# Attention scores from two fp32r parts in the two row halves of the array, instead of three bf16 parts over all rows

## The edit

Queries and keys are split into two fp32r parts (high, low). A head's rows are now 48 (three products) with one or two rows for a constant, a mask or the shift, 50 or 51 in all. Even heads lie in rows 0 to 63 and odd heads in rows 64 to 114 of the same stack, eight pairs of heads instead of sixteen heads; a pair's two products go to two PSUM banks, one per head, and both banks have to be free before the pair starts. Scratch writes are fp32. The ScalarE copies of the middle part and the GpSimd subtractions of the low part are gone; the shift has two parts instead of three.

```diff
-        stack = [sb(f"stack{i}", [P, 2, H, T], BF16) for i in range(2)]
+        stack = [sb(f"stack{i}", [P, 2, PAIRS, T], F32R) for i in range(2)]
-        qp = sb("qp", [P, 3, FC, T], BF16)
+        qp = sb("qp", [P, 2, FC, T], F32R)
...
+FIRST_SHIFT, FIRST_PART, END_SHIFT = 14, 16, 114
+HEAD_ROWS = ((slice(0, 64), slice(64, END_SHIFT)), (slice(0, 64), slice(64, END_SHIFT + 1)))
...
@@ SyncE: 14 loads of constant rows at the start, and the scratch
+            for i in range(2):
+                sp.dma_start(bass.AP(scr[i].tensor, 0, [[(Q_ROWS - 2) * PAIRS * T, 2], [T, 2 * PAIRS], [1, T]]),
+                             rows[0:2, None, :].to_broadcast([2, 2 * PAIRS, T]).bitcast(F32)).then_inc(stack_consts, 16)
+                for side, first, end, at in ((qst, 0, 1, 64), (qst, 1, 16, 1), (qst, END_SHIFT, END_SHIFT + 1, 64),
+                                             (kst, 0, 1, 0), (kst, 1, 16, 65), (kst, PARTS_END, END_SHIFT, 64)):
...
-            def write_parts(par, row, parts, written):
-                for c in range(FC):
-                    dst = bass.AP(scr[par].tensor, (6 * DH * c + row) * 8 * T,
-                                  [[T, P], [DH * 8 * T, 3], [1, T]])
-                    sp.dma_start(dst, parts[:, :, c, :]).then_inc(written, 16)
+            def write_q_high(par):
+                for c in range(FC):
+                    sp.dma_start(block_rows(par, 2 + 4 * DH * c, DH),
+                                 qp[:, 0, c, :].bitcast(F32)[:, None, :].to_broadcast([P, 2, T])).then_inc(q_written, 16)
+            def write_q_low(par):
+                sp.dma_start(block_rows(par, 2 + 2 * DH, DH), qp[:, 1, :, :].bitcast(F32)).then_inc(q_written, 16)
+            def write_k_high(par):
+                sp.dma_start(block_rows(par, Q_ROWS + DH, DH), kp[:, 0, :, :].bitcast(F32)).then_inc(k_written, 16)
+            def write_k_low(par):
+                sp.dma_start(block_rows(par, Q_ROWS, 3 * DH), kp[:, 1, :, :].bitcast(F32)).then_inc(k_written, 16)
...
@@ TensorE
             def scores_for_max(st, g):
+                short = layer == 1 and not st.full
+                if short and g % 2:
+                    return
...
+                after(pe, s1_free, UNITS * n + 2 * g)
+                if short:
+                    for i in range(2):
+                        for qh in range(TC):
+                            for c, r in enumerate(HEAD_ROWS[1]):
+                                at = P * (2 * i + qh)
+                                last = mm(s1ps[c][:, at:at + P], qst[par][r, g + i, P * qh:P * (qh + 1)],
+                                          kst[par][r, g + i, P:T], start=True, stop=True, skip_group_check=True)
...
                 for qh in range(TC):
-                    u = 2 * g + qh
-                    after(pe, s1_free, UNITS * n + u - 1)
-                    bank = s1ps[u % 2]
-                    for i in range(2):
-                        h = 2 * g + i
-                        last = mm(bank[:, T * i:T * (i + 1)], qst[par][0:PARTS, h, P * qh:P * (qh + 1)],
-                                  kst[par][0:PARTS, h, :], start=st.L["B1"] == 0, stop=True,
-                                  skip_group_check=True)
-                    last.then_inc(s1_full, 1)
+                    for c, r in enumerate(HEAD_ROWS[layer]):
+                        last = mm(s1ps[c][:, T * qh:T * (qh + 1)], qst[par][r, g, P * qh:P * (qh + 1)],
+                                  kst[par][r, g, :], start=layer == 0, stop=True, skip_group_check=True)
+                        if qh == TC - 1:
+                            last.then_inc(s1_full, 1)
 
             def scores(st, g):
+                if short and g % 2:
+                    return
+                after(pe, exp_done, UNITS * n + 2 * g)
+                if short:
+                    for i in range(2):
+                        for c, r in enumerate(HEAD_ROWS[1]):
+                            last = mm(s2ps[c][:, T * i:T * (i + 1)], kst[par][r, g + i, P:T], qst[par][r, g + i, :],
+                                      start=True, stop=True, skip_group_check=True)
...
+                for kh in range(TC):
+                    for c, r in enumerate(HEAD_ROWS[layer]):
+                        last = mm(s2ps[c][:, T * kh:T * (kh + 1)], kst[par][r, g, P * kh:P * (kh + 1)],
+                                  qst[par][r, g, :], start=layer == 0, stop=True, skip_group_check=True)
...
@@ VectorE, ScalarE, GpSimd
-            def qk_split(st, use, parts, hi_at, high, mid):
...
-                if st.L["A"] == 1:
-                    v.tensor_tensor(parts[:, 1, :, :].rearrange("p c t -> p (c t)"), bank[:, :], hi, ALU.subtract)\
-                     .then_inc(mid, 1)
-                v.tensor_tensor(flat(rest[:, :, :]), bank[:, :], hi, ALU.subtract).then_inc(free, 1)
+            def qk_split(st, use, parts, high):
+                bank, free = opened(st, use)
+                after(dve, high, st.n(2) + 1)
+                v.tensor_tensor(flat(parts[:, 1, :, :]), bank[:, :], flat(parts[:, 0, :, :]).bitcast(F32),
+                                ALU.subtract).then_inc(free, 1)
...
-                a.copy(parts[:, 1, :, :], rest[:, :, :]).then_inc(mid, 1)
...
-                p.tensor_tensor(parts[:, lo_at, :, :], rest[:, :, :], parts[:, 1, :, :],
-                                ALU.subtract).then_inc(low, 1)
```

More of the change, by code:

```diff
@@ L116, in ms_slot, with sh0_slot, bank_uses @@
     return None if L["C"] is None else 6
-def bank_uses(L):
+def sh0_slot(s):
+    return 4 if s >= SPARE else 5
+def bank_uses(s):
+    L = stages(s)
     uses = []
@@ L146, in bank_uses @@
             uses.append("ms")
-        if g == 5 and L["B1"] is not None:
+        if g == sh0_slot(s) and L["B1"] is not None:
             uses.append("sh0")
+        if g == 4 and L["R"] is not None:
+            uses.append("bcR")
         if g == 7 and L["N"] == 0:
@@ L206, in key_halves, with weight_columns @@
     return (1,) if layer == 1 and not full else (0, 1)
-def exp_slot(layer, full, g, kh):
-    return g if key_halves(layer, full) == (1,) else (2 * g + kh) % E_RING
+def weight_columns(layer, full, h, kh):
+    if key_halves(layer, full) == (1,):
+        return 2 * (h // 4) + h % 2, T * ((h // 2) % 2)
+    return h % E_RING, T * kh
 def after(eng, sem, count):
@@ L305, in build @@
         rstd = sb("rstd", [P, 4], F32)
-        nmax = sb("nmax", [P, 2, TC, 8], F32)
+        nmax = sb("nmax", [P, 2, TC, 2, 4], F32)
         units = sb("units", [P, 8], F32)
[L308 to L311, removed]
+        nparts = sb("nparts", [P, TC, 2, 2, 4], F32R)
+        rows = sb("rows", [P, T], F32R)
+        nT = rows[0:16, :]
         mask_row = rows[32:33, :]
@@ L328, in build @@
         work = [pb("work0"), pb("work1"), acc]
-        scr = [nc.dram_tensor(f"scr{i}", (2, 6 * DH, 8 * T), BF16, kind="Internal").ap() for i in range(2)]
+        scr = [nc.dram_tensor(f"scr{i}", (Q_ROWS + K_ROWS, PAIRS * T), F32, kind="Internal").ap() for i in range(2)]
         x_loaded, xt_loaded = sem("x_loaded"), sem("xt_loaded")
@@ L448, in _ @@
             load_x(0)
+            sp.wait_ge(rows_set, 2)
+            for i in range(2):
[3 more added lines that the diff above has]
+                                             (kst, 0, 1, 0), (kst, 1, 16, 65), (kst, PARTS_END, END_SHIFT, 64)):
+                    k = end - first
+                    sp.dma_start(side[i][first:end, :, :].bitcast(F32),
+                                 rows[at:at + k, None, :].to_broadcast([k, PAIRS, T]).bitcast(F32))\
+                      .then_inc(stack_consts, 16)
             sp.wait_ge(x_loaded, 16)
@@ L500, in step @@
                 rows_scaled = held(n_x)
-                scratch_read = held(48 * (n_a - 1))
-                a_split = held(n_a + 1)
-                a_written = held(32 * (n_a + 1))
+                scratch_read, loaded_last = held(32 * (n_a - 1)), held(32 * n_a)
+                a_high = held(n_a + 1)
+                q_all, k_all = held(48 * (n_a + 1)), held(32 * (n_a + 1))
+                a_low = {}
+                if L["A"] is not None:
+                    for use in ("Q", "K"):
+                        b, k = st.bank(use)
+                        a_low[use] = (work_free[b], held(k + 1))
                 heads_used = [held(UNITS * n_b2 + 8), held(UNITS * n_b2 + 16)]
@@ L516, in rows_in @@
                     after(sp, *rows_made[half_])
-                    sp.dma_start(qst[par if half_ else 1 - par][MASKED:ROWS, 8 * half_:8 * half_ + 8, :],
-                                 nT).then_inc(shift_loaded[half_], 16)
+                    for c, first in enumerate((FIRST_SHIFT, PARTS_END)):
+                        sp.dma_start(qst[par if half_ else 1 - par][first:first + 2, 4 * half_:4 * half_ + 4, :]
+                                     .bitcast(F32), rows[8 * c:8 * c + 8, :].bitcast(F32)).then_inc(shift_loaded[half_], 16)
                 def load_swap(slot):
@@ L541, in step, with query_out @@
                 load_swap(4)
```

(166 more changed lines are left out.)

130 lines of the change are left out of this document (44 added, 86 removed).

## The computation

```python
# x: (16, 256, 256); 16 heads of 16 dimensions in both layers
# layer 0, inside x = x + layer0(x, t):
a = x + attention(rmsnorm(x, t, g1, b1), Wq, Wk, Wv, Wo)      # q @ k.T / sqrt(16), softmax, @ v
x = x + a + swiglu(rmsnorm(a, t, g2, b2))                      # hidden size 1024
# layer 1: the same attention with a mask of keys, no FFN
scores = einsum('bhsd,bhtd->bhst', q, k) * 16 ** -0.5
scores = where(mask, -inf, scores)
out = softmax(scores) @ v @ Wo.T
x = x + rms(out) * rms_scale * (1 + scale) + shift
```

## The kernel as it stood

| | |
|---|---|
| median of 3 runs | 945.57 us (944.29 to 945.66) |
| the profiled execution | 951.32 us, span 949.3 us |
| TensorE matmul busy | 889.9 us, 94% |
| VectorE busy | 597.1 us, 63% |
| ScalarE busy | 526.7 us, 55% |
| GpSimd busy | 401.7 us, 42% |
| DMA of the data queue | 94.69 MB, 40.4% of 16 engines' span |

### One profiled run, no edit

One profiled execution on the slowest core, in us unless ns is written; L12 is line 12 of the kernel. 1 busy time (PEld: TensorE's weight loads), 2 busy tenths in 40 slices (PEclk: granted clock), 3 DMA queues, 4 the chain that ended last, 5 costly groups with the idle time before them and its releaser, 6 DMA issues. The chain is left out here.

```text
span 949.3 us, 24392 instructions
## 1 busy us (share of the span) xinstructions
PE 889.9 (94%) x8042; PEld 744.7 (78%) x8042; DVE 597.1 (63%) x1259; ACT 526.7 (55%) x1110; POOL 401.7 (42%) x609
## 2 busy tenths in 40 slices
PE   8678999999999999999999999999998989999883
PEld 5355698888988988889889888898897767777662
DVE  3766567566666675666656666555556777777642
ACT  2246556546465565464655654554455657666652
POOL 2764343434444434334444343444443545454421
PEclk9788899999999999999999999999999999999987
DMA  5764423422233233322332233124234676766711
GB/s 166 195 161 108 107 69 74 106 70 57 71 93 80 67 73 89 84 56 67 89 89 67 63 92 84 36 68 113 52 85 119 156 178 171 178 170 167 177 41 36
DMA packets 93775, 95.50 MB, mean 101 GB/s; under 512 B 8240, under 2 KB 74576, under 8 KB 93712
## 3 DMA queue, kind: packets, MB, share of 16 engines
q1 hardware_dynamic: 93712, 94.69, 40.4%
HBM read 64.50 MB, written 29.36 MB: 99 GB/s over the span
## 5 line engine op out<-in xcount | busy, mean ns | idle before, releaser
L1221 ACT ACTIVATE E<-s2ps 128x512 f32<-128x512 f32 x384 | 213.9, 596 | 174.7 <-PE s2ps L675 117.6
L996 DVE TENSOR_REDUCE nmax<-s1ps 128x2 f32<-128x512 f32 x256 | 163.9, 683 | 32.4 <-PE s1ps L652 32.1
L1111 DVE SCALAR_TENSOR_TENSOR th<-th,work 128x256 f32<-128x256 f32 x128 | 53.7, 420 | 162.4 <-ACT th L1239 162.4
L583 PE MATMUL work<-xch,Gh 128*128 128x256 f32 x512 | 152.0, 297 | 0.0
L1541 POOL TENSOR_TENSOR hl<-hf,hh 128x256 fp32r<-128x256 f32 x128 | 97.1, 759 | 123.7 <-PE acc L585 74.9
L584 PE MATMUL work<-xcl,Gh 128*128 128x256 f32 x512 | 144.8, 283 | 0.0
L585 PE MATMUL work<-xch,Gl 128*128 128x256 f32 x512 | 144.6, 282 | 0.0
L675 PE MATMUL s2ps<-stack 100*128 100x256 bf16 x768 | 129.6, 278 | 6.2 <-DMA stack<-rows 3.3
L583 PEld LDWEIGHTS work<-xch,Gh 128*128 128x128 f32 x512 | 97.4, 190 | 8.0 <-issue 6.8
L989 DVE TENSOR_REDUCE nmax<-s1ps 128x4 f32<-128x512 f32 x128 | 85.3, 683 | 26.5 <-PE s1ps L637 26.3
L691 PE MATMUL pvps<-E,vaug 128*17 128x256 f32 x1536 | 96.3, 384 | 2.2 <-ACT E L1221 2.2
(11 more groups left out here) (148 smaller groups left out, 2112.7 us busy)
## 6 DMA issues: line engine op xcount, KB each, us to landing
scr<-qp SPq DMA_DIRECT2D x64, 192.0 KB, 2.3
scr<-kp SPq DMA_DIRECT2D x64, 192.0 KB, 2.3
stack<-scr SPq DMA_DIRECT2D x64, 192.0 KB, 3.0
stack<-scr SPq DMA_DIRECT2D x96, 128.0 KB, 3.3
stack<-scr SPq DMA_DIRECT2D x32, 384.0 KB, 4.6
stack<-scr SPq DMA_DIRECT2D x32, 256.0 KB, 5.2
xt<-x_rows SPq DMA_DIRECT2D x16, 256.0 KB, 4.4
X<-xT SPq DMA_DIRECT2D x16, 256.0 KB, 4.4
```

The costliest lines, as they stand in the source:

```text
L583: mm(out, lh, rh, start=first, stop=False, skip_group_check=True)
L996: v.tensor_reduce(nmax[:, g // 4, qh, 2 * (g % 4):2 * (g % 4) + 2], s1ps[u % 2][:, :].rearrange("p (h t) -> p h t", h=2), AX_X, ALU.max, n ...
L1111: v.scalar_tensor_tensor(th[:, i % 2, :], th[:, i % 2, :], 1.0, bank[:, 0:T], ALU.add, ALU.mult).then_inc(silu_ready, 1)
L1221: a.activation(E[:, exp_slot(st.L["B2"], st.full, g, kh), :], s2ps[g % 2 if short else u % 2][:, :], ACT.Exp, scale=SCORE_SCALE).then_inc( ...
```

## Forecast, written ahead of the run

TensorE was taken to set the time in both layers. Savings of 54 us in layer 0 and 13 us in layer 1, 67 us, less about 12 us taken back, gave 890 us, range 862 to 932 us.

## Measured

New time over old: 1.105, so slower.

| | before | changed |
|---|---|---|
| median | 945.62 us (944.29 to 949.80, 4 runs) | 1045.66 us (1044.72 to 1049.07, 4 runs) |
| ratio | | 1.105 (95% interval 1.100 to 1.110) |
| the profiled execution | 951.32 us, span 949.3 us | 1044.72 us, span 1042.9 us |

The changed kernel takes 100 us more. Where they come from shows in the instruction that adds the residual in layer 0, once for each of the 16 batches. The view of the tile `X` gives its durations and its first and last start; first the kernel before, then the changed one.

What follows compares the result with a forecast made beforehand.

Steps and rivals of the forecast that it cites:

- contention: Both layers: waits for both score banks, larger scratch writes, fourteen constant loads, layer 1 nearer VectorE and DMA; together about 12 us back.
- The saving in layer 0: Layer 0 score products: eight per slot fall from 0.9 to 0.48 us, 0.42 us in 8 slots of 16 batches, 54 us.
- The pair's price: Score products of 256 columns: upper-row and lower-row product together cost 0.12 us if they overlap.
- the row halves overlap: TensorE score products: upper and lower rows run together, 0.48 instead of 0.96 us a slot in layer 0; taken from the skill.
- The saving in layer 1: Layer 1 score products: 128-column pairs unchanged, the 256-column pair saves 0.10 us in 128 slots, 13 us.
- The way to the other side: Row halves do not overlap: 128 slots lose 0.06 us in layer 0, 0.25 plus 0.02 in layer 1; about 988 us; slower overall 0.16.

## Looking back

### Why the prediction was wrong

Forecast were 890 us, 55 us faster; measured were 1045.66 us, 100 us slower.

**The main cause: one load described with an outermost size of 3.** The change reads the 96 key rows of the stack (the split queries and keys, one row after the other) back from the scratch in HBM, as three overlapping blocks of 32 rows in one load. With the same bytes read in three loads of 32 rows each, the changed kernel took 963.1 us instead of 1045.7 us: 83 of the 100 us. TensorE's matmuls no longer waited for the stack (9.9 us in the changed kernel) and for its shift rows, the negated maxima that the exponentials need (42.9 us). Layer 1, from the last residual of layer 0 to the end, fell from 372.2 to 300.6 us, and the start, up to the first residual, from 112.1 to 101.2 us. That the division of the load is at work, and not its length or the keys, shows in the query rows: with the key reads in three loads and the query rows read as 96 and 4 rows the kernel took 962.9 us, as 94 and 6 rows 1092.6 us.

The Trainium skill (DMA: Bandwidth & Descriptors, "Why a DMA increments its semaphore by 16 and not by 1") says that a transfer uses the largest number of engines, up to 16, that divides the outermost size of both sides. That would be, as an estimate from this rule, 3 engines for the change's key reads, 10 for its 100 query rows, 16 for 32 or 96 rows, 2 for 94. The traces agree. They keep the start and duration of every packet: between 800 and 900 us, exactly 3 packets are under way in 29% of the time in the changed kernel and in 3% with the key reads in three loads; with the 94 rows it is exactly 2 in 45%. They also keep every arrival at the semaphore of a piece of the stack (its query and its key loads): 15 in the changed kernel, 59 with three key loads, 69 with 96 and 4 query rows, 58 with 94 and 6. These are the engines of the rule, with one arrival more for each load on fewer than 16: 10 + 3 + 2, 10 + 48 + 1, 16 + 4 + 48 + 1, and 2 + 6 + 48 + 2.

An outermost size of 3 that is only written so costs nothing: the kernel before, with 48 adjacent rows described as 3 blocks of 16, took 948.9 us against 948.4 us.

**How slow reads of the keys cost layer 1 so much.** What is issued behind such a read lands behind it. One key read was issued at 801.61 us, and its last arrival was at 810.75; the shift rows of 8 KB, issued from 802.42 on, were there at 811.23, 8.8 us later, and the scores that need them started at 811.27 after 3.30 us of idling. With the key reads in three loads, shift rows issued at 808.67 us were there after 3.6 us. TensorE's granted clock fell as well. In that wait, at 809.75 us, it went to the lower of its two levels, 1.2 instead of 2.4 GHz, and until 816.58 us full products of 256 columns followed each other after 0.21 us instead of 0.12. Layer 1 of the changed kernel, and then of the one with the key reads in three loads (behind the length of the stretch the busy time of TensorE's matmuls and their number, at the end the granted clock, the DMA share and GB/s):

```profile
670.70:1042.90 372.20, 284.86 (x2480) 231.15 (x2478) 173.53 (x380) 169.40 (x335) 80.07 (x123) 0.87 0.35 119
```

```profile
660.00:960.60 300.60, 259.99 (x2480) 208.20 (x2479) 171.10 (x380) 169.10 (x335) 80.08 (x123) 0.95 0.49 146
```

Of the 71.6 us between them, 46.7 us are idle time of the matmuls (87.3 instead of 40.6 us) and 24.9 us are the same matmuls taking longer, at a mean granted clock of 0.87 instead of 0.95. The waits listed for the two queues, 42.9 + 25.1 + 9.9 + 3.0 = 80.9 us, come near the loss of layer 1 by chance: the weight loads wait at the same time as the matmuls, and the clock's part is not in them.

In layer 0 the same slow reads cost nothing (558.6 us with them, 558.8 us without). There a batch takes some 37 us; in layer 1 it took 14.5 us before the change, so that the reads of a batch have less time. That this is the reason is argued, not tested.

**The step that failed first: contention was sized at part of 12 us, by the mean DMA share.** The prediction listed the larger scratch writes, the 14 constant loads and a layer 1 nearer to its DMA limit, and gave all of it about 12 us together with the waits for score banks. Of the DMA engines it looked at the mean share alone, 0.59, and the reads back from the scratch were not on its list. The read of the keys, as it was described, cost 83 us. The fault was not in the bytes: it was in the shape of that read, and the share fell to 0.40 where it hurt. Without it the forecast would still have been wrong, by the two savings below: with the key reads in three loads the kernel was 15 us slower than before, not 55 us faster.

**The saving in layer 0 was 5 us, not 54.** The prediction took a slot's eight score products from 0.9 to 0.48 us, at 0.12 us a pair if the two row halves run together. The pair's price was right: with the products for the maxima made twice in layer 0, two more pairs in each slot cost 0.24 us on the timeline, and 0.19 us by the measured time (987.7 against 963.1 us). What was left out is the way into the row halves and out again. In the slot before the change the last full product starts at 392.71 us, the first score product at 392.83, and the two full products behind the eight score products are:

```profile
393.64 0.36 PE L583 MATMUL work<-oh,Wh 128*128 128x256 f32 x1
393.84 0.28 PE L584 MATMUL work<-ol,Wh 128*128 128x256 f32 x1
```

The same slot of the changed kernel, in the timeline:

```profile
405.34 0.28 PE L637 MATMUL acc<-hh,Ul 128*128 128x256 f32 x1
405.55 0.50 PE L702 MATMUL s1ps<-stack 64*128 64x256 f32 x4
405.89 0.40 PE L730 MATMUL s2ps<-stack 64*128 64x256 f32 x4
406.21 0.39 PE L635 MATMUL work<-oh,Wh 128*128 128x256 f32 x1
406.44 0.28 PE L636 MATMUL work<-ol,Wh 128*128 128x256 f32 x1
```

From the last full product before the scores to the second one behind them, the slot takes 1.13 us before the change (392.71 to 393.84) and 1.10 us after it (405.34 to 406.44). The products themselves got 0.15 us shorter (from 0.81 to 0.66 us, first score product to next full one; the forecast's 0.9 us for eight was 0.09 us too much), and the ways in and out 0.12 us longer. Four pairs and two full products at 0.12 us each would be 0.72 us; the other 0.38 us are the gap into the row halves (0.21 instead of 0.12 us), the pairs for the maxima (0.34 us for two, where two added ones took 0.24), those for the exponentials (0.32 us to the next full product instead of 0.24), and the way back (0.23 us between the two full products instead of 0.12). 8 slots of 16 batches at 0.03 us are 4 us, and 5.2 were measured. This slot is of the commonest kind; slots with other neighbours go from a loss of 0.03 us to a gain of 0.22 us. The way back was visible before the change as well (0.20 us), so part of the price was there to be read. What causes the gaps is not shown; a weight load that is not hidden at these crossings is one guess.

**That the row halves overlap was right, and not enough.** The prediction let the two products of a pair run together, which no row showed then. The Trainium skill says so (TensorE: Matmul & The Clock Gate, "Part 3: Packing small matmuls — row/col tiling"): matmuls in different row groups overlap. The kernel with the products made twice agrees, at 0.12 us a pair. What it costs to go into the packed form and out again has to be added from the traces.

**The saving in layer 1 did not come.** Forecast were 13 us. With the key reads in three loads, layer 1 took 300.6 us against 290.0 us before the change. The eight 128-column products of two slots cost 0.50 us there, 0.12 us a pair as assumed, but the four of 256 columns 0.38 us to the next instruction instead of 0.24:

```profile
795.99 0.66 PE L693 MATMUL s1ps<-stack 64*128 64x128 f32 x8
796.49 0.45 PE L721 MATMUL s2ps<-stack 64*128 64x256 f32 x4
796.87 1.09 PE L781 MATMUL work<-ident,oT 128*128 128x128 f32 x8
797.80 0.38 PE L862 MATMUL acc<-ident,nparts 128*16 128x128 f32 x2
798.82 0.36 PE L637 MATMUL work<-xnh,Wh 128*128 128x256 f32 x1 [0.63 <-DVE on L1078]
```

That makes 0.88 us for two slots, against the 0.90 us that their products took before the change (0.45 us in each of two slots), so next to no time is won. Waits for other engines, such as the 0.63 us for VectorE's division in the last line, come on top: in layer 1 TensorE's matmuls waited 9.7 us for that division, 1.1 us before the change.

**The way to the other side was not the one named.** The prediction's way to a slower kernel, 988 us, was that the row halves do not overlap; they do, and the kernel got slower for another reason.

**What stays open.** With the key reads in three loads the kernel is still 1.5% slower than before (963.1 against 948.4 us). By stretches that is 5.7 us lost at the start, 5.0 us won in layer 0 and 10.6 us lost in layer 1, of which 8.0 us are idle time of TensorE's matmuls (40.6 instead of 32.6 us) and 2.6 us longer work. The fourteen constant loads, which SyncE issues from 7.95 to 19.8 us, and the grouping of two slots' scores into one, with both banks free, are candidates, and so are the works of layer 1 that the change moved to other slots; none of them was taken out by itself.

### What to carry to other kernels

Look at the outermost size of both sides of every load that a change writes anew: here a 3 in front of overlapping blocks cost 83 us (one in front of adjacent rows nothing) and a 94 where a 96 would do 130 us, more than the 67 us of arithmetic that the change was meant to save. A falling mean DMA share together with late landings of transfers that the change did not touch was the sign of it. And price a faster form of a short piece of work with its way in and out, from the starts of the rows on either side, not from its inner step alone.

### What the hardware showed that was not expected

A transfer on the same queue, with bytes and shape unchanged, went from 2.3 to 12.8 us to landing while the mean DMA share fell from 0.59 to 0.40. Loading 94 and 6 rows instead of 96 and 4 made the kernel 13% slower (1092.6 against 962.9 us), and between 800 and 900 us exactly 2 packets were under way in 45% of the time. Two fp32r products of 64 and 50 rows cost 0.12 us together, as one of 128 rows does, but a group of four such pairs between full products took 0.38 us more than its products at 0.12 us each.
